# Attention with a relative term: V for eight heads, output gathered by stage, scratch laid out by partition, and narrow query tiles that share PSUM banks

**Trace summary.** The page is one execution under the profiler, slowest core; times in us unless marked ns, Lnnn a source line. Parts: engine busy times, 40 slices in busy tenths (PEclk is TensorE's granted clock), DMA queues, the critical chain, the costliest instruction groups (busy, mean ns, idle before and its releaser), DMA issues. The chain is left out here.

```text
span 1391.0 us, 33992 instructions
## 1 busy us (share of the span) xinstructions
PE 1245.6 (90%) x8515; PEld 864.8 (62%) x8516; DVE 1088.3 (78%) x3360; ACT 852.3 (61%) x1851; POOL 496.8 (36%) x610
## 2 busy tenths in 40 slices
PE   4599999999999999999999577998999999999995
PEld 2378777787777777777777344444555555555552
DVE  4488888888888888888888546687887777777774
ACT  1789888898888988889888434343223333333332
POOL 2223333333333333333333010578703344333333
PEclk9699999999999999999999899999999999999998
DMA  6558787877878778787787855335743333333332
GB/s 171 175 176 257 247 259 223 256 250 241 259 224 264 245 241 254 226 272 239 241 253 227 252 184 158 96 126 131 274 77 61 57 53 57 57 53 57 56 53 30
DMA packets 211326, 244.45 MB, mean 176 GB/s; under 512 B 25176, under 2 KB 171360, under 8 KB 211264
## 3 DMA queue, kind: packets, MB, share of 16 engines
q1 hardware_dynamic: 193280, 210.18, 49.5%
q0 software_dynamic: 17984, 33.67, 11.1%
HBM read 128.62 MB, written 115.18 MB: 175 GB/s over the span
## 5 line engine op out<-in xcount | busy, mean ns | idle before, releaser
L1456 PE MATMUL ph<-W,xT 128*128 (+1 forms) x824 | 390.3, 596 | 0.0
L371 ACT ACTIVATE S<-S,low 128x128 f32<-128x128 f32 (+3 forms) x515 | 288.4, 561 | 47.3 <-DVE low L486 36.1
L493 DVE COPY PT<-pT 128x384 f32<-128x384 f32 (+3 forms) x512 | 249.5, 487 | 37.2 <-PE pT L651 31.4
L651 PE MATMUL pT<-ident,S 128*128 128x128 f32 x1280 | 239.6, 285 | 17.0 <-DVE att L511 11.0
L486 DVE CUSTOM_DVE_ANT_0 S<-pK,R 128x128 f32<-128x128 f32 (+3 forms) x516 | 246.9, 479 | 3.8 <-PE pK L644 1.1
L366 ACT ACTIVATE E<-pE 128x128 f32<-128x128 f32 (+3 forms) x532 | 227.6, 430 | 31.8 <-PE pE L639 29.1
L311 POOL TENSOR_SCALAR_AFFINE_SELECT R<-R 128x512 f32<-128x512 f32 x130 | 82.8, 637 | 372.2 <-DMA R<-rel 371.5
L639 PE MATMUL pE<-er,qz 128*128 128x128 f32 (+3 forms) x532 | 178.9, 340 | 38.1 <-ACT E L366 30.9
L1456 PEld LDWEIGHTS ph<-W,xT 128*128 128x128 f32 x824 | 141.7, 192 | 100.2 <-issue 100.1
L644 PE MATMUL pK<-kz,qz 128*128 128x128 f32 (+3 forms) x516 | 202.9, 394 | 0.3 <-DVE low L486 0.3
L651 PEld LDWEIGHTS pT<-ident,S 128*128 128x128 f32 x1280 | 148.2, 144 | 76.2 <-DVE att L511 29.0
(11 more groups left out here) (165 smaller groups left out, 1965.7 us busy)
## 6 DMA issues: line engine op xcount, KB each, us to landing
rel<-E SPq DMA_DIRECT2D x33, 1024.0 KB, 4.9
R<-rel SPq DMA_DIRECT2D x33, 1024.0 KB, 6.2
rel<-E SPq DMA_DIRECT2D x33, 768.0 KB, 4.1
R<-rel SPq DMA_DIRECT2D x33, 768.0 KB, 6.8
rel<-E SPq DMA_DIRECT2D x33, 512.0 KB, 4.3
R<-rel SPq DMA_DIRECT2D x33, 512.0 KB, 5.1
scratch<-in_L_ffn_w_dram SPq DMA_DIRECT2D x40, 256.0 KB, 3.6
xrow<-slot_rows SPq DMA_DIRECT2D x71, 128.0 KB, 2.0
```

The source lines that it names most:

```text
L371: nc.scalar.activation(s, s, ACT.Exp, bias=low[i][:, h:h + 1], scale=-1.0).then_inc(expd, 1)
L493: nc.vector.tensor_copy(PT[n % 2][:, h, 0:i + 1, :], place(n, h)[:, 0:i + 1, :]).then_inc(t_out, 1)
L651: last = nc.tensor.transpose(place(n, h)[:, j, :], S[i][:, h, j * P:(j + 1) * P], ident[:])
L1456: return nc.tensor.matmul(ph[k][:], xT[k][:, c, :], W13[:, e, c, at:at + F2], start=(c == 0), stop=(c == KD - 1))
```

**Starting point.**

| what | before |
|---|---|
| time, median of three runs | 1393.54 us |
| profiled execution, its own time | 1392.57 us |
| its span | 1391.0 us |
| TensorE, VectorE, ScalarE, GpSimd busy in the span | 1245.6, 1088.3, 852.3, 496.8 us |
| DMA packets; under 2 KB | 211326; 171360 |
| share of the 16 DMA engines from 400 to 493 us | 0.80 |
| one stage (first 128x384 product at 402.70, the next stage's at 424.09) | 21.4 us |
| mean of one output copy `oT`, reciprocal, division, addition (400 to 493 us) | 291, 173, 218, 317 ns |
| mean of one copy of `E` of 128x128, 128x256, 128x512 | 276, 375, 591 ns |
| GpSimd idle for the load of `R` from 400 to 493 us | 49.7 us, 18 times |

**Computes.**

```python
def _skew(QEr):
    B, H, R, C = QEr.shape
    padded = jnp.pad(QEr, ((0, 0), (0, 0), (0, 0), (1, 0)))
    return padded.reshape(B, H, C + 1, R)[:, :, 1:, :]
...
    QEr = jnp.einsum('bhsd,ld->bhsl', q, Er_s)
    attn = (jnp.einsum('bhsd,bhtd->bhst', q, k) + _skew(QEr)) / math.sqrt(dh)
    attn = jnp.where(causal, attn, -jnp.inf)
    out = jnp.einsum('bhst,bhtd->bhsd', softmax(attn), v)
...
x = x + tanh(g_xattn[0]) * attention(layernorm(x), ctx, ctx, ...)
x = x + tanh(g_ffn[0]) * ffn(layernorm(x), ...)
```

**Change tried.**

`V` is made for two stages (eight heads) at once, in every second stage. `pO` keeps the four units of a stage side by side, and copying, turning back, inverting, dividing and adding are done once for a stage, in its successor's first unit. `rel` is laid out by partition, so that a partition's four heads are one run in DRAM. In the units of 128 and of 256 keys, four and two heads share one bank of `pE` and of `pT`, with one copy for each bank; the first unit's four heads are all turned at the second head's turn. Semaphores count fills of banks in place of heads.

```diff
-        V = [sb(f"V{i}", [P, TB, HS, VW]) for i in range(2)]
+        V = [sb(f"V{i}", [P, TB, 2 * HS, VW]) for i in range(2)]
...
-        rel = [[nc.dram_tensor(f"rel{c}_{i}", [HS, P, WIDTH[i]], F32) for i in range(TB)]
+        rel = [[nc.dram_tensor(f"rel{c}_{i}", [P, HS * WIDTH[i]], F32) for i in range(TB)]
...
+            if i == 3 and c % 2 == 0:
+                return []
...
+        SHARE = [4, 2, 1, 1]
...
+        def heads(i, h):
+            return range(h, h + SHARE[i]) if h % SHARE[i] == 0 else range(0)
+        def turn_heads(i, h):
+            return (range(HS) if h == 1 else range(0)) if i == 0 else heads(i, h)
...
-                sp.dma_start(rel[c % 2][i][:].rearrange("h p w -> p h w"), E[i][:]).then_inc(e_dram[n % 2], 16)
+                sp.dma_start(rel[c % 2][i][:], E[i][:].rearrange("p h w -> p (h w)")).then_inc(e_dram[n % 2], 16)
...
-                src = bass.AP(tensor=d.tensor, offset=d.offset + P - 1, ap=[[w - 1, P], [P * w, HS], [1, w]])
+                src = bass.AP(tensor=d.tensor, offset=d.offset + P - 1, ap=[[w - 1, P], [1, w]])
...
                     for h in range(HS):
-                        if h == 1:
+                        if h == 1 and i == 0:
                             copy_o(b, n - 1)
-                        copy_t(b, n, h)
-                        if h == QUERY:
-                            invert(b, n)
-                        if h == QUERY + 1:
-                            add(b, n)
+                        if turn_heads(i, h):
+                            copy_t(b, n, turn_heads(i, h))
+                        if h == QUERY and i == 0:
+                            invert(b, c)
+                        if h == QUERY + 1 and i == 0:
+                            add(b, c)
...
-                        if h == QUERY:
-                            divide(b, n)
+                        if h == QUERY and i == 0:
+                            divide(b, c)
...
+                    dve.wait_ge(av, ended(b, n - 1))
...
             def values(c, tiles):
-                n = HS * DH
+                n = 2 * HS * DH
+                at = c // 2 * n
...
-                        last = nc.tensor.matmul(pO[ROWS * h:ROWS * (h + 1), 0:P], V[c % 2][:, j, h, :], PT[n % 2][:, h, j, :],
+                        last = nc.tensor.matmul(pO[ROWS * h:ROWS * (h + 1), i * P:(i + 1) * P], V[c // 2][:, j, c % 2 * HS + h, :], PT[n % 2][:, h, j, :],
...
                         if h == 1:
                             sums(b, n - 1)
-                        pe.wait_ge(expd, u * HS + h + 1)
-                        turn(b, n, h)
-                        if h == QUERY:
-                            by_query(b, n)
+                        if turn_heads(i, h):
+                            pe.wait_ge(expd, u * HS + turn_heads(i, h)[-1] + 1)
+                            turn(b, n, turn_heads(i, h))
+                        if h == QUERY and i == 0:
+                            by_query(b, c)
                         pe.wait_ge(scored, (UNITS * b + nu) * HS + h - 1)
                         products(cu, iu, h)
-                        pe.wait_ge(e_out, (UNITS * b + ne) * HS + h - 1)
-                        relative(ce, ie, h, 0)
+                        if heads(ie, h):
+                            pe.wait_ge(e_out, filled(b, ne, h) - 1)
+                            relative(ne, heads(ie, h))
```

**Forecast.** It took the attention stages to be bound by TensorE, in narrow tiles by its waits for VectorE's copies. Per stage 0.8 (V) plus 0.7 (waits) less 0.3 (new wait), 32 x 1.2, gave 38 us: 1355 us, range 1320 to 1386.

**After the run.** Change in run time: +1.9%.

The changed kernel took 1420.43 us (median of 4 runs, 1417.13 to 1421.7) against 1393.5 us before: 1.0194 times the time, 95% interval 1.0173 to 1.0214. It is slower by 27 us. The profiled execution has a span of 1415.4 us.

A forecast was written before the change was run, and what follows sets the result against it.

The forecast's parts named there:

- less 0.3 for a new wait: First tile of each stage: TensorE turns four heads at once, so needs the fourth exponent; 0.3 us per stage deducted.
- strongest way to slower: New wait costs full 0.65 us, serial full-bank copies follow, V's saving hides behind ScalarE: 1414 us; slower overall given 0.06.
- the 0.8 us of V: TensorE, each stage: half as many V matmuls of double width save 0.8 of 1.9 us, counted fully as gain.
- about 0.7 of the 1.6 us that the transposes wait for VectorE: TensorE's transposes, each stage: fewer, larger VectorE copies and output operations shorten their wait by about 0.7 us.
- 2 us net a stage: VectorE's work removed per stage by merging copies, reciprocals, divisions and additions: 3 us gross, about 2 net of overlap.
- The DMA's larger packets: Larger packets shorten a transfer, but VectorE's scores do not wait for it: gain counted as nothing.

**Why the prediction was wrong.**

**The main cause.** The prediction said 38 us faster, and the kernel became 27 us slower. About 21 of these 27 us are one wait at the passage from one stage to the next (a stage's fourth tile and the next stage's first): TensorE turns the first tile's four heads at once and so needs the fourth exponent at the second head's turn, and on ScalarE that exponent stands behind two placements of q (copies of two heads' rows, 1.28 us together). With that exponent moved ahead of the two placements, and nothing else changed, the kernel took 1397.87 us, 1.0045 instead of 1.0194 times the time before, and TensorE's wait for exponents fell from 23.4 to 6.3 us. That is shown by a run. In the two kernels in which each head of that tile is turned by itself the wait is gone too (the transposes waited for an exponent once, 2.1 and 1.7 us). The other 6 us are the passages in which V is made for eight heads (9.94 against 9.05 us in the mean, 16 times, 14 us more), less what the passages without V gained (9.60 against 10.29, 11 us less), and some 4 us from the second and third tiles; this is a reading of tile lengths, good to a microsecond or two, not a separate run. With V for eight heads as the only change, the passages in which it is made took 9.42 us in the mean, so V accounts for less than half of their lengthening; the rest is not taken apart.

**The terms of the sum.** In a stage the forecast was 1.2 us faster: 0.8 for V's matmuls and 0.7 for VectorE's shorter work, less 0.3 for the new wait. Measured were 0.86 us slower. V alone made a stage 0.16 us slower (5 us over 32 stages) and the wait cost 0.65 (21 us over 32), which leaves about nothing where the 0.7 stood; this last is a subtraction, and the effects here do not simply add. So the largest error is the 0.8, the next the 0.7, and the wait was priced 0.35 too low.

**The step "less 0.3 for a new wait".** The wait was named, with the exponent and its place, and the prediction's strongest way to slower held it at the full 0.65 us, with 1414 us. The price was taken from one passage of the kernel before, where the fourth exponent ended 0.65 us after the second head's turn began, and was halved without a row for the halving. ScalarE's chain of four placements and the exponents between them takes about as long in every passage read: 3.4 us in two of the changed kernel (449.15 to 452.59 and 427.14 to 430.58 us), 3.6 in one before (418.67 to 422.25). What changes is when TensorE comes to the turn: where V was taken out of the stage it came sooner and the wait was 1.05 us; where V was made, 0.3 us. The mean of the two, 0.68, is close to the price before the halving. In the passages without V the saved time itself became the wait.

**The step "the 0.8 us of V".** The duration was right (V's matmuls fell from 8.4 to 4.4 us in 93) and its place on the path was wrong. The kernel before with V for eight heads as its only change took 1396.29 us, 5 us more than the kernel before, which took 1391.17 beside it. In the tile without V TensorE then waits up to 1.0 us for VectorE's copy of 128x512 (the prediction's way to slower had V's saving hide behind ScalarE); in the tile with V its matmuls take 2.2 us, about what they took in every stage before (2.1), and VectorE's eviction of V is 0.69 us instead of 0.42. A TensorE that is busy 92% was read as the bound; its work could go and its waits took the room.

**The step "about 0.7 of the 1.6 us that the transposes wait for VectorE".** The removed work was sized well: 2 us net a stage were forecast, and VectorE's busy time went from 80.45 us in 93 at 21.84 us a stage to 68.98 in 93 at 22.70, that is from 18.9 to 16.8 a stage. The second tile became 0.16 us shorter by all this, the third 0.2 longer (half of that is two stretches of half clock). With the exponent moved ahead, the gathered output was worth about 10 us (1397.87 us, against 1407.59 with the output done for each tile again), so a part does lie on the path; with the exponent late it cost 7 to 8 us (1420.43 against 1412.23 us), and the passages from stage to stage were 10.13 and 10.68 us with it and without it. Whether the gathering helps depended on where the exponent stands.

The Trainium skill's page "Perfetto Trace Analysis", section "Optimizing Scalar/DVE Operations", says that grouping into larger operations can improve throughput "if the engine is saturated". The trace agrees with the condition: VectorE was busy 87% of the stretch before, so it already had idle time, and when the grouping had cut its work to 74% the stage was 0.86 us longer.

**What was right.** The durations: 2 us less work a stage on VectorE and 0.8 on TensorE were forecast, and 2.1 and 0.9 went. The DMA's larger packets were counted as nothing, and no row speaks against that: the packets were halved, the DMA's share fell from 0.80 to 0.68, and VectorE waited for no load in either kernel. But the layout was not run by itself, so its part stays open.

**What stays open.** With the first tile's heads turned one by one, and with no shared banks, the kernel took 1442.21 and 1412.83 us, of which about 43 and 21 us are a stall of VectorE at the end of the loop over batches, by the lengths of the tiles behind it; the changed kernel has no such stall, and its length is only in part explained (last section). What sharing is worth by itself is therefore not measured.

**What to carry to other kernels.**

Before batching small operations, find for the batch's last member where its producer stands in the other engine's program order; the batch starts when the last one is ready, and the order that was harmless for single pieces becomes a wait. When all engines are busy near 90% and hand each other small pieces, taking work from one of them, even the busiest, can buy nothing, as V's matmuls did here: look at which wait would end next, and price a wait from the producer's chain, not from the distance seen in one passage. Then try the cheap reordering first: moving one instruction a stage gave back 21 of 27 us.

**What the runs showed of the hardware.**

**A wait of 1 us was at times followed by half the clock.** One passage of the changed kernel, microsecond by microsecond (the stretch, its length, busy time and instructions of TensorE's matmuls, its weight loads, VectorE, ScalarE and GpSimd, then TensorE's granted clock, the DMA share and GB/s):

```profile
405.00:406.00 1.00, 0.69 (x28) 0.43 (x16) 0.35 (x3) 0.98 (x2) 0.00 (x0) 1.00 1.00 414
406.00:407.00 1.00, 0.25 (x1) 0.26 (x2) 0.46 (x1) 0.97 (x3) 0.17 (x1) 0.81 1.10 434
407.00:408.00 1.00, 1.00 (x6) 1.00 (x6) 0.11 (x1) 0.50 (x2) 0.81 (x2) 0.50 1.00 410
408.00:409.00 1.00, 1.00 (x7) 1.00 (x6) 0.96 (x4) 0.04 (x1) 0.74 (x2) 0.50 0.95 401
409.00:410.00 1.00, 1.00 (x6) 1.00 (x5) 0.84 (x2) 0.47 (x1) 0.13 (x1) 0.50 0.14 57
410.00:411.00 1.00, 1.00 (x10) 1.00 (x10) 0.72 (x4) 0.66 (x2) 0.51 (x1) 0.99 0.00 0
```

The engine stood 1.05 us for the exponent, from 405.70 to 406.75, and near the end of this wait the granted clock fell from 1.00 to 0.50, that is from 2.4 to 1.2 GHz; it came back at 410. Four transposes took 1.11 us instead of 0.65. This passage from stage to stage was 11.64 us long instead of 10.68. In the passage at 452 us, with the same wait of 1.05 us, the clock stayed at 1.00. In the profiled execution it fell in four stretches of the attention after its first 100 us, two of them at this wait (the passages became 1.0 us longer) and two in third tiles (8.85 us instead of 7.27); in the profile before the change in none. That is some 5 us of the 27 in this execution.

**A stall at a loop's end, and the packet of instructions that ended it.** With the first tile's heads turned one by one, VectorE stood 4.1 to 4.7 us between the last instruction of the loop over batches and its first, seven times, with no engine's work and no load of data to release it; with no bank shared 2.3 us, seven times; with the output done for each tile 0.6 us, before the change 0.3 to 0.4, and in the changed kernel not at all. The Trainium skill's page "Runtime: NRT & Kernel Launch", section "Instruction fetch mechanics", says that a taken branch whose target is not in the instruction memory's window forces a fetch by DMA before execution goes on. The traces agree: in each of the 14 stalls of over 2 us one packet of 8192 bytes begins on the queue of instructions (q14), and VectorE starts 1.65 to 1.73 us after it has landed. Between 115 and 780 us the changed kernel moves no packet on that queue; every kernel with a stall moves about five in each pass of the loop. VectorE ran 2800 instructions in the changed kernel and 2896 in the one that stood longest. Why the packet begins 2.2 to 2.6 us after VectorE came to a stop in that kernel, and 0.3 us after it with no bank shared, is not shown. TensorE stood with VectorE, and its granted clock fell to 0.50 after all seven stalls of 4.1 to 4.7 us and after four of the seven of 2.3 us.
